# One attention and channel-mix kernel: one lot of value products per group, another pairing of projection halves, half-height transposes, and new step tables

**Profile.** How to read it: one execution, slowest core, us unless ns; L and a number is a source line. 1 busy time by engine, 2 the same in 40 slices (tenths; PEclk the granted TensorE clock), 3 DMA queues, 4 the chain that set the end, 5 groups by cost and what they waited for, 6 DMA issues and landing times. The chain is left out here.

```text
span 1607.7 us, 46736 instructions
## 1 busy us (share of the span) xinstructions
PE 1528.0 (95%) x16896; PEld 1137.7 (71%) x16896; DVE 1407.9 (88%) x5106; ACT 1086.7 (68%) x1480; POOL 1139.6 (71%) x1641
## 2 busy tenths in 40 slices
PE   4899999999999999999999999999999999999975
PEld 3677777777777777777777777777777777777743
DVE  6889998999999999999999899989998999899871
ACT  3376776677777667777667777666776766677752
POOL 5568777677777777877777777776787777787641
PEclk9999999999999999999999999999999999999997
DMA  4324445433444433444543344443344454244411
GB/s 135 81 69 106 96 115 122 111 81 87 105 109 117 118 98 79 104 98 115 122 114 83 82 99 113 119 116 89 79 106 106 116 121 102 71 103 99 102 30 41
DMA packets 92710, 159.09 MB, mean 99 GB/s; under 512 B 30016, under 2 KB 62912, under 8 KB 92480
## 3 DMA queue, kind: packets, MB, share of 16 engines
q1 hardware_dynamic: 92480, 156.10, 40.7%
HBM read 18.61 MB, written 16.78 MB: 22 GB/s over the span
## 5 line engine op out<-in xcount | busy, mean ns | idle before, releaser
L607 DVE CUSTOM_DVE_ANT_0 top<-top,causal 128x512 f32<-128x512 f32 (+3 forms) x2048 | 947.7, 519 | 140.3 <-PE top L698 137.1
L513 ACT ACTIVATE probs<-score 128x1024 f32<-128x1024 f32 x640 | 656.8, 1026 | 283.0 <-PE score L716 276.1
L413 POOL TENSOR_SCALAR_AFFINE_SELECT probs<-probs 128x256 f32<-128x256 f32 (+1 forms) x896 | 415.2, 485 | 302.0 <-ACT probs L513 299.7
L698 PE MATMUL top<-k_stack,q_stack 63*128 63x512 f32 (+3 forms) x2048 | 519.4, 339 | 22.3 <-DVE maxes L607 22.2
L698 PEld LDWEIGHTS top<-k_stack,q_stack 63*128 63x128 f32 x2048 | 321.4, 186 | 174.9 <-DVE maxes L607 108.8
L716 PE MATMUL score<-q_stack,k_stack 64*128 64x512 f32 (+3 forms) x2048 | 418.5, 335 | 10.6 <-ACT probs L513 6.3
L740 PE MATMUL attn<-probs,v_ones 128*17 128x512 f32 (+3 forms) x4096 | 332.5, 443 | 0.9 <-POOL probs L413 0.9
L716 PEld LDWEIGHTS score<-q_stack,k_stack 64*128 64x128 f32 x2048 | 274.8, 186 | 43.9 <-ACT probs L513 27.9
L607 DVE DVE_READ_ACCUMULATOR2_ANT maxes<- 128x1 f32 x2048 | 288.9, 141 | 0.0
L793 PE MATMUL bank<-w_o,mix_k 64*128 64x256 f32 x1536 | 158.1, 285 | 14.7 <-POOL mix_k L379 12.9
L740 PEld LDWEIGHTS attn<-probs,v_ones 128*17 128x17 f32 x4096 | 93.4, 98 | 106.4 <-issue 78.5
(11 more groups left out here) (76 smaller groups left out, 2065.0 us busy)
## 6 DMA issues: line engine op xcount, KB each, us to landing
q_stack<-split_a SPq DMA_DIRECT2D x192, 256.0 KB, 4.5
k_stack<-split_b SPq DMA_DIRECT2D x192, 256.0 KB, 6.1
x_in<-x SPq DMA_DIRECT2D x32, 512.0 KB, 3.9
o_c<-o_cols SPq DMA_DIRECT2D x256, 64.0 KB, 2.3
out<-total SPq DMA_DIRECT2D x32, 512.0 KB, 2.9
q_stack<-shifts SPq DMA_DIRECT2D x512, 2.0 KB
dens<-o_cols SPq DMA_DIRECT2D x128, 8.0 KB
o_inv<-dens SPq DMA_DIRECT2D x64, 16.0 KB
```

What stands on the lines that cost most here:

```text
L413: ins = nc.gpsimd.affine_select(out=view, in_=view, compare_op=ALU.is_ge, fill=0.0, base=0, pattern=[[0, view.shape[1]], [1, P]], channel_ ...
L513: nc.scalar.activation(probs[:, (NS * b + j) % NPB, :, :], score[:, :, :], ACT.Exp).then_inc(exp_done, 1)
L607: ins = nc.vector.tensor_tensor_reduce(out=part, in0=part, in1=causal[:, SEQ - keys:SEQ], scale=1.0, scalar=LOWEST, op0=ALU.add, op1=ALU.m ...
L698: ins = nc.tensor.matmul(top[u][:, at:at + keys], q_stack[side][rows_of, at_pair, tile * P:(tile + 1) * P], k_stack[side][rows_of, at_pair ...
```

**Timings so far.**

| | before |
|---|---|
| time, median of 3 | 1623.82 us (1623.49 to 1624.02) |
| profiled execution, its own time | 1609.57 us |
| its span | 1607.7 us |
| PE (TensorE matmul) busy | 1528.0 us (95%) |
| DVE (VectorE) busy | 1407.9 us (88%) |
| ACT (ScalarE) busy | 1086.7 us (68%) |
| POOL (GpSimd) busy | 1139.6 us (71%) |

**Computes.**

```python
xn = _layernorm(x, axis=-1)                      # x is (32, 512, 256), float32
x = x + attention(xn, q_proj, k_proj, v_proj, o_proj) + channel_mix(xn, W_r, W_k, W_v, mu_r, mu_k)

# attention: 16 heads of 16, causal
scores = einsum('bhqk,bhsk->bhqs', q, k) / sqrt(16)
attn = softmax(where(causal, scores, -inf))
out = einsum('hdv,bhsv->bsd', o_w, einsum('bhqs,bhsk->bhqk', attn, v))

# channel mix: x_prev is x moved by one token
xr = mu_r * x + (1.0 - mu_r) * x_prev
xk = mu_k * x + (1.0 - mu_k) * x_prev
r = sigmoid(xr @ W_r.T)
out = r * (square(relu(xk @ W_k.T)) @ W_v.T)
```

**Patch.** There is one lot per group, issued at the end of the group's last step. A step's list of projections and the lists of all other engines are new. The first half of `r` runs beside the last half of `kf`; before, each of the two ran alone. The eight 128-row transposes become sixteen of 64 rows: for each token tile the two row halves go to different banks, and in the second round, after the first has ended, each goes to the other bank. GpSimd waits for both banks of the transposes. The banks of the projections are dealt out anew.

```diff
--- before.py
+++ after.py
@@ -65,83 +65,86 @@
                 2: [(0, pair, 2), (SEQ // 2, pair + 1, 2)]}[kind]
 
 
-    LOTS = [(g * GS + a, g * GS + z) for g in range(GROUPS) for a, z in ((0, 2), (2, 5))]
-    NL = len(LOTS)
-    LAG = 2
-    lot_of = [n for n, (a, z) in enumerate(LOTS) for _ in range(a, z)]
+    NL = GROUPS
 
 
 
     PE_WORK = {
         0: [(("v", 0, 1), ("k", 1, 1))],
-        2: [(("v", 1, 1), ("v", 0, 1))],
-        3: [(("kf", 0, 1), ("v", 1, 1)), (("kf", 1, 1), ("kf", 0, 1))],
-        4: [(None, ("kf", 1, 1))],
-        7: [(("r", 0, 1), None)],
-        8: [(("xT", 0, 2), ("xT", 0, 2)), (("xT", 1, 2), ("xT", 1, 2))],
-        9: [(("r", 1, 1), ("r", 0, 1))],
+        1: [(("v", 1, 1), ("v", 0, 1))],
+        2: [(("kf", 0, 1), ("v", 1, 1))],
+        4: [(("kf", 1, 1), ("kf", 0, 1))],
+        5: [(("r", 0, 1), ("kf", 1, 1))],
+        7: [(("r", 1, 1), ("r", 0, 1))],
+        8: [(("xT", 0, 2), ("xT", 1, 2))],
         10: [(("wv", 0, 1), ("r", 1, 1))],
-        12: [(("wv", 1, 1), ("wv", 0, 1))],
-        14: [(("op", 0, -1), ("wv", 1, 1)), (("op", 1, -1), ("op", 0, -1))],
+        11: [(("wv", 1, 1), ("wv", 0, 1))],
+        12: [(("op", 0, -1), ("wv", 1, 1))],
+        13: [(("op", 1, -1), ("op", 0, -1))],
         15: [(("q", 0, 2), ("op", 1, -1))],
-        17: [(("q", 1, 2), ("q", 0, 2))],
-        19: [(("k", 0, 2), ("q", 1, 2)), (("k", 1, 2), ("k", 0, 2))],
+        16: [(("q", 1, 2), ("q", 0, 2))],
+        17: [(("k", 0, 2), ("q", 1, 2))],
+        18: [(("k", 1, 2), ("k", 0, 2))],
     }
     ACT_WORK = {
-        0: [("k", 0, 1)],
+        0: [("copy", 3, -1)],
         1: [("k", 1, 1)],
-        3: [("copy", 3, -1), ("v", 0, 1)],
-        4: [("hi_r", 0, 1), ("kf", 0, 1)],
-        5: [("hi_r", 1, 1), ("kf", 1, 1)],
-        7: [("v", 1, 1), ("square", 0, 1)],
-        8: [("copy", 0, 0), ("square", 1, 1)],
-        9: [("xT", 0, 2), ("xT", 1, 2)],
-        11: [("hi_o", 0, -1), ("r", 0, 1), ("r", 1, 1)],
-        12: [("hi_x", 0, 2)],
-        13: [("copy", 1, 0), ("hi_o", 1, -1)],
-        14: [("hi_x", 1, 2)],
+        2: [("v", 0, 1)],
+        3: [("v", 1, 1), ("hi_r", 0, 1)],
+        4: [("hi_r", 1, 1)],
+        5: [("kf", 0, 1)],
+        6: [("copy", 0, 0)],
+        7: [("kf", 1, 1)],
+        8: [("square", 0, 1), ("r", 0, 1)],
+        10: [("square", 1, 1), ("xT", 0, 2), ("xT", 1, 2), ("hi_o", 0, -1)],
+        11: [("hi_o", 1, -1)],
+        12: [("hi_x", 0, 2), ("r", 1, 1)],
+        13: [("hi_x", 1, 2)],
+        14: [("copy", 1, 0)],
         16: [("hi_k", 0, 2)],
+        17: [("q", 0, 2)],
         18: [("copy", 2, 0)],
-        19: [("q", 0, 2), ("hi_k", 1, 2), ("q", 1, 2)],
+        19: [("q", 1, 2), ("k", 0, 2), ("hi_k", 1, 2)],
     }
     DVE_WORK = {
-        0: [("k", 0, 1), ("stats", 0, 2)],
-        1: [("stats", 1, 2), ("stats", 2, 2)],
-        2: [("stats", 3, 2), ("moments", 0, 2), ("k", 1, 1), ("mix_r", 0, 1), ("moments", 1, 2), ("moments", 2, 2), ("moments", 3, 2), ("ln", 0, 2)],
-        3: [("mix_r", 1, 1)],
-        4: [("turned", 2, 0)],
-        6: [("recip", 0, -1)],
-        8: [("spread", 0, -1)],
-        9: [("mult", 0, -1)],
-        10: [("turned", 3, 0)],
-        11: [("mult", 1, -1)],
-        13: [("wv", 0, 1)],
-        14: [("wv", 1, 1), ("mix_k", 0, 2), ("turned", 0, 1)],
-        15: [("op", 0, -1)],
-        16: [("op", 1, -1)],
-        18: [("mix_k", 1, 2), ("q", 0, 2)],
-        19: [("q", 1, 2), ("turned", 1, 1)],
+        0: [("k", 1, 1)],
+        1: [("mix_r", 0, 1)],
+        2: [("mix_r", 1, 1)],
+        4: [("stats", 0, 2), ("stats", 1, 2), ("turned", 2, 0), ("stats", 2, 2), ("moments", 0, 2), ("stats", 3, 2), ("moments", 1, 2), ("moments", 2, 2), ("moments", 3, 2), ("ln", 0, 2), ("recip", 0, -1)],
+        7: [("spread", 0, -1)],
+        9: [("mult", 0, -1), ("mult", 1, -1)],
+        11: [("turned", 3, 0), ("wv", 0, 1)],
+        12: [("wv", 1, 1)],
+        13: [("mix_k", 0, 2)],
+        14: [("turned", 0, 1), ("op", 0, -1)],
+        15: [("op", 1, -1)],
+        17: [("q", 0, 2)],
+        18: [("mix_k", 1, 2)],
+        19: [("q", 1, 2), ("k", 0, 2), ("turned", 1, 1)],
     }
     POOL_WORK = {
-        2: [("lo_k", 1, 1)],
-        3: [("rstd", 0, 2)],
-        4: [("lo_r", 0, 1), ("rows", 0, 2), ("rows", 1, 2), ("rows", 2, 2)],
-        5: [("lo_r", 1, 1)],
-        6: [("rows", 3, 2)],
-        7: [("square", 0, 1), ("square", 1, 1), ("lo_square", 0, 1)],
-        8: [("lo_square", 1, 1), ("d", 0, 2)],
-        11: [("lo_o", 0, -1)],
-        13: [("lo_o", 1, -1), ("x", 0, 2), ("x", 1, 2), ("d", 1, 2)],
-        14: [("res", 0, 1), ("res", 1, 1)],
-        16: [("res", 2, 1), ("lo_k", 0, 2), ("res", 3, 1)],
+        0: [("lo_k", 1, 1)],
+        3: [("lo_r", 0, 1)],
+        4: [("lo_r", 1, 1)],
+        5: [("square", 0, 1), ("rstd", 0, 2), ("rows", 0, 2), ("rows", 1, 2)],
+        6: [("rows", 2, 2), ("rows", 3, 2)],
+        7: [("square", 1, 1)],
+        9: [("lo_square", 0, 1), ("lo_square", 1, 1)],
+        10: [("lo_o", 0, -1), ("d", 0, 2), ("lo_o", 1, -1)],
+        11: [("x", 0, 2)],
+        14: [("x", 1, 2), ("res", 0, 1)],
+        15: [("res", 1, 1)],
+        17: [("d", 1, 2), ("res", 2, 1)],
+        19: [("res", 3, 1), ("lo_k", 0, 2)],
     }
 
 
     NR = 3
-    SLOTS = [begun for j in range(NS) for begun, _ in PE_WORK.get(j, []) if begun]
+    SLOTS = [slot for j in range(NS) for begun, finished in PE_WORK.get(j, [])
+             for slot in ([begun, finished] if begun and begun[0] == "xT" else [begun] if begun else [])]
     bank_of = {
-        ("v", 0): 1, ("v", 1): 2, ("kf", 0): 1, ("kf", 1): 0, ("r", 0): 0, ("xT", 0): 1, ("xT", 1): 2, ("r", 1): 1,
-        ("wv", 0): 2, ("wv", 1): 0, ("op", 0): 1, ("op", 1): 2, ("q", 0): 0, ("q", 1): 1, ("k", 0): 2, ("k", 1): 0,
+        ("v", 0): 2, ("v", 1): 0, ("kf", 0): 1, ("kf", 1): 0, ("r", 0): 2, ("r", 1): 0, ("xT", 0): 2, ("xT", 1): 1,
+        ("wv", 0): 2, ("wv", 1): 1, ("op", 0): 2, ("op", 1): 1, ("q", 0): 0, ("q", 1): 2, ("k", 0): 1, ("k", 1): 0,
     }
 
     def has(batch):
@@ -220,6 +223,7 @@
         filled = {(kind, m): sem(f"filled_{kind}{m}") for kind, m, _ in SLOTS}
         drained = {(kind, m): sem(f"drained_{kind}{m}") for kind, m, _ in SLOTS}
         halved = {(kind, m): sem(f"halved_{kind}{m}") for kind, m, _ in SLOTS if kind != "xT"}
+        crossed = sem("crossed")
         x_hi, x_split, apart_ready, mix_summed, mix_hi, mix_split = (
             sem("x_hi"), sem("x_split"), sem("apart_ready"), sem("mix_summed"), sem("mix_hi"), sem("mix_split"))
         qk_hi, act_hi, squared, act_split = sem("qk_hi"), sem("act_hi"), sem("squared"), sem("act_split")
@@ -359,6 +363,7 @@
                     nc.gpsimd.tensor_tensor(rstd[:, :], var_eps[:, :], minus_half[:, :], ALU.pow).then_inc(rstd_ready, 1)
 
                     if has(p - 1):
+                        pool.wait_ge(filled["xT", 0], p)
                         pool.wait_ge(filled["xT", 1], p)
                 if kind == "rows":
                     pool.wait_ge(rstd_ready, p + 1)
@@ -502,13 +507,13 @@
                 if kind == "copy":
                     wait(act, den_in, 16 * GROUPS * p)
                     wait(act, o_in[m // 2], 16 * 4 * p)
-                    act.wait_ge(lot_done, NL * p + 2 * (m + 1))
+                    act.wait_ge(lot_done, NL * p + m + 1)
                     nc.scalar.copy(o_cols[:, m, :], attn[:, :]).then_inc(o_copied, 1)
 
             def exps(b, j):
 
                 turns, at = divmod(NS * b + j - NPB, NS)
-                wait(act, lot_done, NL * turns + lot_of[at] + 1)
+                wait(act, lot_done, NL * turns + at // GS + 1)
                 act.wait_ge(score_filled, NS * b + j + 1)
                 nc.scalar.activation(probs[:, (NS * b + j) % NPB, :, :], score[:, :, :], ACT.Exp).then_inc(exp_done, 1)
 
@@ -718,16 +723,13 @@
                 if u == 0 and n == len(parts) - 1:
                     ins.then_inc(score_filled, 1)
 
-            def lot(b, n, parity):
+            def lot(b, g, parity):
                 if not has(b):
                     return
-                first, end = LOTS[n]
-                g = n // 2
-                if n % 2 == 0:
-                    wait(pe, o_copied, GROUPS * b + g)
-                pe.wait_ge(masked, NS * b + end)
+                wait(pe, o_copied, GROUPS * b + g)
+                pe.wait_ge(masked, NS * b + GS * (g + 1))
                 todo = []
-                for j in range(first, end):
+                for j in range(GS * g, GS * (g + 1)):
                     kind, pair = STEPS[j]
                     for at, at_pair, tile in score_parts(kind, pair):
                         for u in range(2):
@@ -772,14 +774,19 @@
                 if kind == "op":
                     pe.wait_ge(o_split, CH * (p + 1))
 
-            def transposes(slot, b):
-                kind, m, ahead = slot
-                if not has(b + ahead):
-                    return
```

(32 more changed lines are left out.)

**Estimate beforehand.** The prediction took TensorE as the bound: about 2.3 us of 47.7 saved per batch, less 0.7 given back, nets 1.6 us, 51 us over 32 batches, giving 1573 us, range 1545 to 1618.

**Effect.** The edit cost 4.0% of the run time.

The changed kernel takes 1687.83 us (median of 4 runs, 1685.71 to 1691.95) against 1623.86 us before: a ratio of 1.0397, 95% interval 1.0374 to 1.0420. It is slower by 64 us. The profiled execution of before was about 14 us faster than its median, so the two spans, 1607.7 and 1688.0 us, differ by 80 us; the times differ by 64. That execution also had more of TensorE's clock than others: the mean granted clock was 0.985 of full speed in it, and 0.967 to 0.983 in 21 executions of before timed beside the experiments, of which the one at 0.983 took 1612.7 us and the one at 0.967 took 1628.8.

A forecast was written before the change was run, and what follows sets the result against it.

The forecast's parts named there:

- TensorE's saved work: Pairing of halves, fewer lots and reshaped transposes on TensorE: together about 2.3 us less of 47.7 us per batch.
- 98% busy share: Middle of the run: TensorE busy for 982.28 of 1000 us, VectorE for 909.52, so TensorE bounds the kernel.
- the given-back term: TensorE waiting for VectorE, maxima held up by lots without lag, and masks needed at once: 0.7 us per batch lost again.
- the 1.6 us per turn: Net gain per batch after the loss given back: 1.6 us, 51 us over 32 batches.
- The 3.0 us: TensorE's existing wait for VectorE in one batch before the change, read as 3.0 us.
- the pairing: Keys' last half and receptance's first half run as a pair on TensorE: saves about 1.3 us per batch.
- The lot of 32 matmuls: Four of eight lots go, each saving 0.13 us of shape change behind and as much ahead: 1.0 us per batch.
- The transposes: On TensorE, sixteen of half height with a wait in the middle should cost the same 1.09 us as the eight.
- the prediction's strongest rival: At four group ends lots wait for exponential and mask, VectorE starves: 1.3 us per batch more, 1665 us; chance of slower 0.15.
- Its second half: At the group ends, 2.3 us without new maxima starve VectorE, whose delay comes back at TensorE.

**Why the prediction was wrong.**

**The main cause.** The change was slower because its new lists laid work in steps of the turn's first half where TensorE and VectorE then wait for each other, while TensorE's saved work was not on the path. TensorE's work fell by 2.3 us per turn (turns at the full clock, 46.6 to 44.3) and its idle time rose by 3.7 (0.8 to 4.5). Two places were found by moving them. One is the spreading of the inverses on VectorE, 1.33 us behind a transfer, set one step earlier than before (behind step 7's maxima); the other is the pair of the keys' product on TensorE, at step 4 ahead of the lot, with step 3 left empty. Moving the spreading to step 9, where the lot holds TensorE anyway, with the second multiplication to step 10, took the kernel from 1687.8 to 1666.0 us, a third of the 64 us. Moving the keys' pair to step 3 too, with four halves in other banks, took it on to 1640.5 us; the same move and banks without the spreading's took 1694.2 us. So the placement in the first ten steps is worth 47 of the 64 us.

**How the placement cost time.** In two ways: in waits, and in TensorE's clock, which fell behind some of them. The move of the spreading shows the second way alone. In turns in which TensorE's clock stayed full, the changed kernel took 48.75 us and the one with only the spreading moved 48.76; the 22 us came from the clock, which fell in 11 of 26 turns of the changed kernel and in none of 27 with the spreading moved (the mean of all turns went from 49.5 to 48.8 us). With both moved such a turn took 47.75 us. That is 1.0 us per turn, 32 us in 32 turns by estimate, in waits; the other 15 of the 47 us are, by the same estimate, the clock's.

**What bounds the kernel: wrong, and the step that failed.** I took TensorE for the bound from its 98% busy share, priced VectorE's coupling at 0.7 us per batch, and subtracted the rest of the work saved. With two `top` buffers TensorE is never more than a step ahead of VectorE, and VectorE is busy for 43.3 of 47.7 us. A saving on TensorE becomes a wait, most often at the next `top`. Measured, the given-back term was 3.8 us per turn in place of 0.7 (3.7 in turns at the full clock), which turns the 1.6 us per turn that I had as a gain into a loss of 1.3 at the full clock. The 3.0 us that I took for TensorE's wait in one batch before were waits of its weight loads, mostly covered by matmuls; the array idled only 0.8 us per turn. The number that shows that saved work doesn't count: with the pair of halves undone, TensorE did 0.8 us more per turn and the turn stayed at 49.4 us.

**TensorE's saved work: right in sum.** I said 2.3 us per batch, and the traces show 2.0 over all turns (46.8 to 44.8 outside idle time) and 2.3 in those at the full clock. That the sum came out is partly luck, for the terms were off: I put the pairing at 1.3 (twice 1.34 less 1.45 is 1.2) and undoing it added 0.8. The lot of 32 matmuls lasts 2.28 us from its start to the next matmul, where the two of before last 1.42 and 0.98; that is 0.12 saved in each group, 0.5 us per turn in place of 1.0; where the rest comes from, no run separated. The Trainium skill, "TensorEngine Tiling (Array Packing)", section Key Properties, says that changing the tiling mode drains TensorE; a cost of that kind agrees with the smaller work of the new lots, but no run here measured one change of mode by itself.

**The transposes: right.** Eight of 128 rows took 1.09 us; sixteen of 64 rows took 1.01, with a wait for ScalarE of 0.22 us ahead of them.

**Lots without lag wait for exponentials and masks: the prediction's strongest rival named this mechanism, and it wasn't it.** TensorE's matmuls of the lots waited for GpSimd's masks for 2.0 us in the whole run, as the row of the lots on the page of the kernel after has it (busy us, mean ns, then idle us ahead and who ended it); it is a single wait, at the last lot of the run:

```profile
L742 PE MATMUL attn<-probs,v_ones 128*17 128x512 f32 (+3 forms) x4096 | 325.4, 462 | 2.0 <-POOL probs L418 2.0
```

The rival was priced at 1665 us by that wait and by 2.3 us without new maxima. Its second half, VectorE late and TensorE paying for it, is what happened, but not behind the lots: after a lot TensorE went on at once, and the idle time stands at steps 1, 3, 4, 6, 7 and 8, and a little at 12 and 13.

**The new lists: not read.** The prediction has no term for where the work stands. I didn't go through the new list of VectorE against the times of its neighbours. The row of the spreading moving from step 8 to step 7, its transfer behind the `k_stack` ones in the queue, and the empty steps 3 and 6 of TensorE could all be seen in the diff and the kernel, and were left to a flat 0.7 us.

**What stays open.** The best variant still lacks 17 us. Its profiled execution was 33 us longer than that of before, and only 7 of them lie in the 29 turns of the middle. The start is one part: the first exponential began at 75.8 us, not 66.8. The last turn is another, 12 us: it took 50.3 us, not 38.3, at a granted clock of 0.67, not 0.96. Neither was tested. That the 33 us are more than 17 comes mostly from the profiled execution of before, which was 14 us faster than its median. What the four banks bring without the keys' pair, and the spreading's move without the second multiplication's, wasn't separated. What the single lot costs or saves by itself also stays open: in the old lists it made the kernel 21% slower, and the old lots in the new lists 23%, but in both the lists no longer fitted.

**What to carry to other kernels.**

When two engines hand buffers to each other and both are about 90% busy, as here, work taken off one of them may be worth nothing until the other's list leaves room for it; read the list of the partner step by step, and ask which item stands between its last reduction and the buffer that the first engine wants next. An item that waits for a transfer belongs where the other engine has a long stretch of its own. Waits in series hide each other: the banks and the keys' pair were worth nothing ahead of the late spreading and 25 us once it was moved, so a repair that brings nothing may only be the wrong one to do first. And before a gain is put down to a wait, compare turns in which the clock stayed full: one move here brought 22 us and left those turns as long as they were.

**What the runs showed of the hardware.**

TensorE's clock fell behind idle time that came together, though not each time, and the loss landed on the next long stretch. In one turn of the changed kernel TensorE idled 1.38 us ahead of step 9's maxima, and the granted clock then fell to its lower level (the 0.57 below is the mean of a window that lies mostly in it; the levels are 1.2 and 2.4 GHz):

```profile
937.03 0.38 PE L703 MATMUL top<-k_stack,q_stack 63*128 63x256 f32 x1 [1.38 <-DVE maxes L612]
...
938.22 4.04 PE L742 MATMUL attn<-probs,v_ones 128*17 128x512 f32 x32
```

```profile
938.00:942.00 4.00, 4.00 (x34) 1.39 (x33) 3.51 (x10) 2.88 (x5) 2.53 (x3) 0.57 0.00 0
```

That lot took 4.04 us; one at the full clock takes 2.35. Between 150 and 1500 us the records hold 5 such low stretches before, all in step 6, and 11 in the changed kernel, all in step 9, behind the 0.99 us that it idled in step 8; in 15 of its 26 turns the clock stayed full behind nearly the same idle time. They hold 20 with the keys' pair moved (where TensorE's idle time in step 8 was 1.70 us), 2 with the spreading moved as well, and none with the spreading moved alone, although TensorE still idled 4.4 us per turn there, with only 0.31 of it in step 8. The 5 of before are those of the execution at a mean clock of 0.985, where others of the same kernel had 0.967 to 0.983. Step 9 of the changed kernel has a mean of 4.09 us and a median of 3.47. The 0.6 us between them, times 32, is about 20 us, an estimate of what the clock took there, and nearly the 22 us that moving the spreading alone gained.

VectorE's multiplications took longer when they began while GpSimd was at work. In the changed kernel's trace between 150 and 1500 us there are 55 of them: the 29 that began with GpSimd idle took 0.68 to 0.69 us, and the 26 that began during one of its subtractions took 1.76 to 1.78, and the mean over the 41 of the window below is 1.19. Before, 28 of 56 were slowed, to 0.75 to 1.21 us, beside a subtraction or a mask, and the mean is 0.89. The two rows are from the groups of lines of 400 to 1400 us, before and after.

```profile
L568 DVE TENSOR_TENSOR o_c<-o_c,o_inv 128x512 f32<-128x512 f32 x42 | 37.4, 891 | 0.0
```

```profile
L573 DVE TENSOR_TENSOR o_c<-o_c,o_inv 128x512 f32<-128x512 f32 x41 | 47.0, 1188 | 0.0
```

The Trainium skill, "GPSIMD Engine Reference", section Specifications, says that GpSimd shares its SBUF interfaces with VectorE and contends with VectorE instructions that have two SBUF inputs. The multiplication has two, and the trace agrees; it is 0.6 us per turn of VectorE's time, 1.19 less 0.89 for each of two. What that cost the kernel, no run shows.
